# Writing a block-diagonal matmul operand with DMA instead of multiplies on Pool

**Profiler page.** The page is one execution under the profiler, slowest core; times in us unless marked ns, Lnnn a source line. Parts: engine busy times, 40 slices in busy tenths (PEclk is TensorE's granted clock), DMA queues, the critical chain, the costliest instruction groups (busy, mean ns, idle before and its releaser), DMA issues.

```text
span 1195.6 us, 22521 instructions
## 1 busy us (share of the span) xinstructions
PE 1044.4 (87%) x7798; PEld 738.6 (62%) x7798; DVE 550.0 (46%) x1274; ACT 245.3 (21%) x682; POOL 259.4 (22%) x248
## 2 busy tenths in 40 slices
PE   0137889898988988779999999999998889999998
PEld 0134656665665666534444555499998677777776
DVE  5985888888888888701002333422210112312111
ACT  3931222222222222200001111122112431001000
POOL 1043433344333344222332333310000000000000
PEclk9768999999999999979999999999999999999999
DMA  6226655556555565185443434173312530422321
GB/s 133 92 56 193 176 158 159 172 176 188 156 158 160 172 177 177 39 271 158 116 124 105 115 115 146 53 177 35 37 51 93 175 120 1 140 97 79 113 86 53
DMA packets 181191, 149.54 MB, mean 125 GB/s; under 512 B 117165, under 2 KB 145325, under 8 KB 181016
## 3 DMA queue, kind: packets, MB, share of 16 engines
q1 hardware_dynamic: 167816, 121.57, 36.5%
q0 software_dynamic: 7472, 26.88, 6.5%
q10 hardware_dynamic: 5856, 0.44, 0.3%
HBM read 117.27 MB, written 33.68 MB: 126 GB/s over the span
## 4 chain that ended last, share of the span: by engine, by line
PE 79%; DVE 10%; issue 5%; ACT 2%; DMA 2%; ACTq 1%; DVEq 0%; SPq 0%; POOL 0%; POOLq 0%
PE ps L987 26%; PE ps L968 20%; PE ps L859 13%; PE ps L875 10%; DVE ps L1276 2%; PE ps L1027 2%; PE ps L1083 2%; PE ps L941 1%; PE ps L1015 1%; PE ps L868 1%; DVE act L1292 1%; DVE w L1154 1%; ACT w L664 1%; DMA ruv<-k_pad 1%; PE ps L954 1%
## 5 line engine op out<-in xcount | busy, mean ns | idle before, releaser
L859 PE MATMUL ps<-ruv,act 128*128 128x136 bf16 x3072 | 215.3, 228 | 44.4 <-ACT w L664 43.4
L859 PEld LDWEIGHTS ps<-ruv,act 128*128 128x128 bf16 x3072 | 192.5, 101 | 93.6 <-ACT w L664 55.1
L968 PE MATMUL ps<-w,act 128*128 x544 | 240.7, 598 | 0.9 <-ACT act L728 0.8
L1276 DVE COPY_PREDICATED ps<-w,ps 128x384 f32<-128x384 uint8 (+7 forms) x768 | 210.0, 325 | 64.6 <-PE ps L859 56.4
L987 PE MATMUL ps<-mt,xs 128*128 128x512 f32 x768 | 184.4, 399 | 0.0
L968 PEld LDWEIGHTS ps<-w,act 128*128 128x128 f32 x544 | 102.5, 192 | 120.7 <-issue 120.7
L987 PEld LDWEIGHTS ps<-mt,xs 128*128 128x128 f32 x768 | 144.8, 189 | 36.5 <-issue 7.4
L534 POOL TENSOR_TENSOR ruv<-w,cst 128x408 bf16<-128x408 bf16 x128 | 118.1, 944 | 144.0 <-PE ps L859 93.4
L875 PE MATMUL ps<-ruv,w 128*32 128x512 f32 (+3 forms) x1536 | 142.7, 498 | 4.9 <-DMA ruv<-k_pad 4.9
L987 PE MATMUL ps<-w2t,xs 128*128 128x356 f32 (+1 forms) x864 | 140.6, 324 | 0.0
L987 PEld LDWEIGHTS ps<-w2t,xs 128*128 128x128 f32 x864 | 140.0, 188 | 0.5 <-issue 0.5
(11 more groups left out here) (201 smaller groups left out, 722.9 us busy)
## 6 DMA issues: line engine op xcount, KB each, us to landing
ruv<-k_pad SPq DMA_DIRECT2D x128, 256.0 KB, 3.8
act<-code_lo SPq DMA_DIRECT2D x128, 128.0 KB
act<-x_rows SPq DMA_DIRECT2D x32, 512.0 KB, 4.5
ruv<-sorted_rows SPq DMA_DIRECT2D x17, 520.0 KB, 3.5
w<-in_x SPq DMA_DIRECT2D x64, 128.0 KB, 4.3
out_rows<-act SPq DMA_DIRECT2D x16, 512.0 KB, 2.9
w<-in_L_ffn_W SPq DMA_DIRECT2D x8, 512.0 KB, 5.7
w<-in_L_cond_W SPq DMA_DIRECT2D x8, 512.0 KB, 7.1
```

What stands on the lines that cost most here:

```text
L859: mm = pe.matmul(ps[:, 2 + 2 * j + g, at:at + A17 * 8], oh[pr % 2][:, g, k * P:k * P + P], lb[pr % 2][:, g, part].rearrange("p o a -> p (o ...
L968: mm = pe.matmul(ps[:, bank, :], y_t[j % 2][:, k], w01[:, bass.ds(kind * (KC * L) + (L * k + TC * half), TC)], start=(k == 0), stop=(k == ...
L1276: ve.copy_predicated(rows[:, :, :, 0:w], m.unsqueeze(3).broadcast_to([P, 2, 8 * (end - first), w]), rows[:, :, :, w:2 * w]).then_inc(mux[s ...
```

**Old kernel.**

- median of 3 runs: 1199.18 us (1195.33 to 1200.19)
- profiled execution: 1197.46 us
- its span: 1195.6 us
- TensorE / VectorE / ScalarE / Pool busy, whole span: 1044.4 / 550.0 / 245.3 / 259.4 us
- the same from 200 to 300 us, in the quads: 88.8 / 85.2 / 22.5 / 40.1 us
- DMA share and rate from 200 to 300 us: 0.58, 172 GB/s
- L1310, compare to one-hot, 62 times: 108.5 us, mean 1750 ns
- L534, diagonal multiply, 128 times: 118.1 us, mean 944 ns
- L525, mask multiply, 16 times: 34.3 us, mean 2142 ns
- L859, lookup matmuls, 3072 times: 215.3 us busy, idle before them 44.4 us, most of it ended by L664
- DMA from issue to landing: Toeplitz rows 3.8 us, x 4.2 us, tables 4.2 us

**Reference program.**

```python
def _L0_cond_ref(u, length, log_dt, C, log_A_real, A_imag, D):      # one row of x per (batch, feature)
    mask = (jnp.arange(Lq) < length[:, None]).astype(u.dtype)
    u_m = u * mask[:, None, :]
    kernel = _get_kernel(log_dt, C, log_A_real, A_imag, Lq)
    y = irfft(rfft(u_m, n=2 * Lq) * rfft(kernel, n=2 * Lq))[..., :Lq]
    return (y + u_m * D[:, None]) * mask[:, None, :]

def _L0_ffn_ref(x, qweight, lut4, lut8, bias):                       # qweight (8, 1024, 32) int32, bit planes
    mask = jnp.linalg.norm(x, axis=-1) > 64.0
    w_l = dequant_kbit(qweight, lut4, 4)                             # w[o, i] = lut[o, code[o, i]]
    w_h = dequant_kbit(qweight, lut8, 8)
    return jnp.where(mask[..., None], x @ w_h.T, x @ w_l.T) + bias

x = x + _L0_ffn_ref(_L0_cond_ref(x, lengths, ...), qweight, lut4, lut8, bias)
x = x + _L1_ffn_ref(_L1_cond_ref(x, W, b, lora_A, lora_B, lora_ids), W, b, A, Bmat, LiMEs)
```

**Modification.** The tables are no longer multiplied onto the diagonal. `lb` becomes one buffer for all four pairs, zeroed once by Pool, and 16 DMA transfers a quad (8 for each half, one for each of 8 output rows of a group) write the tables from HBM to their places on the diagonal. Within a partition the order is now half, output row, pair, group, part, entry, so the operand of one matmul is 8 runs of 17 elements where it was 136 elements in a row. Pool keeps the mask multiply and the scatter. x of a quad comes in one transfer instead of 4, and each half of the Toeplitz rows in one instead of 4. Two small buffers (`junk`, the rows of the second layer's W) move to other places.

```diff
@@ -164,10 +164,8 @@
             "p (b g k o) -> p b g k o", b=4, g=8, k=KC)
         mask = w2b[:, 6656:7168].bitcast(BF16)
         mask_rev = w2b[:, 7168:7680].bitcast(BF16)
-        lp = w2b[:, 7680:7680 + 8 * LW // 2].bitcast(BF16).rearrange("p (g w) -> p g w", w=LW)
-        lb = [u[:, 512 * i:512 * i + 408].bitcast(BF16).rearrange("p (g s o a) -> p g s o a", g=2, s=3, o=8)
-              for i in range(2)]
-        junk = u[:, 1024:1536].bitcast(BF16)
+        lb = u[:, 0:NPAIR * 408].bitcast(BF16).rearrange("p (f o r g s a) -> p f o r g s a", f=2, r=2, g=2, o=8, s=3)
+        junk = ruv[:, 6 * L:6 * L + 512].bitcast(BF16)
         toe = r3[:, :].rearrange("p (h c) -> p h c", h=4)
         act_f = act[:, :, :].rearrange("p k t -> p (k t)")
         oh = [act_f[:, 16384 + 1024 * i:17408 + 1024 * i].bitcast(BF16).rearrange("p (g c) -> p g c", g=2)
@@ -255,8 +253,8 @@
         k_stored = sem("k_stored"); lo_stored = sem("lo_stored"); parts_stored = sem("parts_stored")
 
         xq_in = sem("xq_in"); toe_hi_in = sem("toe_hi_in"); toe_lo_in = sem("toe_lo_in")
-        conv_hi = sem("conv_hi"); rep_in = [sem("rep_in0"), sem("rep_in1")]; lp_in = sem("lp_in")
-        xm_done = sem("xm_done"); lb_done = sem("lb_done"); oh_done = sem("oh_done")
+        conv_hi = sem("conv_hi"); rep_in = [sem("rep_in0"), sem("rep_in1")]; lb_in = [sem("lb_in0"), sem("lb_in1")]
+        xm_done = sem("xm_done"); lb_zero = sem("lb_zero"); oh_done = sem("oh_done")
         px_full = sem("px_full"); px_free = sem("px_free"); conv_done = sem("conv_done"); ys_done = sem("ys_done")
         sq_done = sem("sq_done"); unit_done = sem("unit_done");
         mux = [sem("mux%d" % n) for n in range(4)]; mux_free = sem("mux_free"); bits_done = sem("bits_done")
@@ -313,7 +311,7 @@
             sp.dma_start(lut_in, a["L0_ffn_lut8"].rearrange("(o p) (a b) -> p o a b", p=P, a=16)).then_inc(lut_loaded, 16)
             sp.dma_start(lut4_in, a["L0_ffn_lut4"].rearrange("(o p) b -> p o b", p=P)).then_inc(lut_loaded, 16)
 
-            sp.dma_start(u[0:E, 0:L], a["L1_ffn_W"][0:E, :]).then_inc(aw_in, 16)
+            sp.dma_start(ruv[0:E, 6 * L:7 * L], a["L1_ffn_W"][0:E, :]).then_inc(aw_in, 16)
             sp.dma_start(aw[:, :, 0:R1_], a["L1_ffn_A"].rearrange("(k p) r -> p k r", p=P)).then_inc(aw_in, 16)
             sp.dma_start(lim_sb[0:E, 0:R1_], a["L1_ffn_LiMEs"]).then_inc(aw_in, 16)
             sp.dma_start(small[R1_:R1_ + E, 3:4], a["L1_ffn_b"][0:E].rearrange("(e one) -> e one", one=1)
@@ -329,15 +327,13 @@
             sp.wait_ge(masks_ready, 1)
             x_h = a["x"].rearrange("b h l -> h b l")
             lo_rep = bass.AP(code_lo.tensor, 0, [[64 * L, NQ], [8 * L, 8], [L, 8], [0, 16], [1, L]])
-            lp_src = lut_parts.rearrange("(q g o) (b w) -> q (o b) g w", q=NQ, g=8, w=LW)
+            lb_src = lut_parts.rearrange("(q f e o) (b w) -> q f o b e w", q=NQ, f=2, e=4, w=LW)
             toe_src = bass.AP(k_pad.tensor, 1, [[4 * KPAD, NQ], [1, P], [KPAD, 4], [1, L]])
 
             def quad_in(q, first):
 
                 sp.wait_ge(xm_done, q + 1)
-                for hh in range(4):
-                    sp.dma_start(xq[32 * hh:32 * hh + 32], x_h[bass.ds(q * 4 + hh, 1)].rearrange("h b l -> (h b) l")
-                                 ).then_inc(xq_in, 16)
+                sp.dma_start(xq, x_h[bass.ds(q * 4, 4)]).then_inc(xq_in, 16)
                 sp.wait_ge(lo_stored, 16)
 
                 def codes_in(half):
@@ -350,22 +346,34 @@
 
                 def toeplitz_in(part, sem_in, used):
                     sp.wait_ge(used, q + 1)
-                    for hh in range(4):
-                        sp.dma_start(toe[:, hh, 512 * part:512 * part + 512],
-                                     toe_src[bass.ds(q, 1), :, hh, 512 * part:512 * part + 512]).then_inc(sem_in, 16)
+                    sp.dma_start(toe[:, :, 512 * part:512 * part + 512],
+                                 toe_src[bass.ds(q, 1), :, :, 512 * part:512 * part + 512]
+                                 .rearrange("q p h l -> (q p) h l")).then_inc(sem_in, 16)
+
+                def tables_in(half):
+
+                    if first:
+                        sp.wait_ge(parts_stored, 16)
+                        sp.wait_ge(lb_zero, 1)
+                    else:
+                        sp.wait_ge(unit_done, q * 12 + 6 * half)
+                    for o in range(8):
+                        sp.dma_start(lb[16 * o:16 * o + 16, half, o].rearrange("b r g s a -> b (r g) (s a)"),
+                                     lb_src[bass.ds(q, 1), half, o].rearrange("q b e w -> (q b) e w")[:, :, 0:3 * A17]
+                                     ).then_inc(lb_in[half], 16)
 
                 codes_in(0)
                 if not first:
                     toeplitz_in(1, toe_hi_in, conv_hi)
                 codes_in(1)
-                sp.wait_ge(parts_stored, 16)
-                sp.wait_ge(lb_done, q * 4 + 4)
-                sp.sem_inc(held, 1)
-                sp.dma_start(lp, lp_src[bass.ds(q, 1)]).then_inc(lp_in, 16)
+                tables_in(0)
                 if first:
+                    tables_in(1)
                     sp.wait_ge(k_stored, 80)
                     toeplitz_in(1, toe_hi_in, conv_hi)
                 toeplitz_in(0, toe_lo_in, conv_done)
+                if not first:
+                    tables_in(1)
 
             quad_in(0, True)
             with sp.Fori(1, NQ) as q:
@@ -497,7 +505,7 @@
         @block.gpsimd
         def _(pl):
             pl.sem_inc(xm_done, 1)
-            pl.sem_inc(lb_done, 4)
+            pl.memset(u[:, 0:NPAIR * 408], 0.0).then_inc(lb_zero, 1)
             pl.memset(parts[:, :, :, 3 * A17:LW], 0.0).then_inc(pad_made, 1)
             pl.memset(zeros, 0.0).then_inc(pool, 1)
             pl.memset(d_col, 0.0).then_inc(pool, 1)
@@ -518,35 +526,26 @@
                 pl.indirect_dma_start(sorted_rows, bass.IndirectOffsetOnAxis(ap=slot[:, 0:1], axis=0), srow, None
                                       ).then_inc(scattered, 16)
 
-            def quad(q, first):
-
-                pl.wait_ge(xq_in, q * 64 + 64)
+            def masked(q):
+
+                pl.wait_ge(xq_in, q * 16 + 16)
                 pl.wait_ge(px_full, q * 2 + 2)
                 pl.tensor_tensor(xm.rearrange("p (c l) -> p c l", c=KC),
                                  xq.rearrange("p (c l) -> p c l", c=KC)[:, :, ::-1],
                                  mask_rev.rearrange("p (c l) -> p c l", c=KC), ALU.mult).then_inc(xm_done, 1)
-                pl.wait_ge(lp_in, q * 16 + 16)
-                for pr in range(NPAIR):
-                    if pr == 3 and not first:
-                        scatter(q - 1)
-                    pl.wait_ge(unit_done, q * 12 + 3 * pr + 3)
-                    for g in range(2):
-                        ins = pl.tensor_tensor(
-                            lb[pr % 2][:, g],
-                            lp[:, 2 * pr + g, 0:3 * A17].rearrange("p (s a) -> p s a", s=3).unsqueeze(2)
-                            .broadcast_to([P, 3, 8, A17]),
-                            cc(C_OWN, 8).unsqueeze(1).unsqueeze(3).broadcast_to([P, 3, 8, A17]), ALU.mult)
-                    ins.then_inc(lb_done, 1)
-
-            quad(0, True)
+
+            masked(0)
             pl.wait_ge(pe_k, 1)
             pl.memset(srow[:, L:ROW], 0.0).then_inc(fill_made, 1)
             pl.memset(fill[:, 0:ROW], 0.0).then_inc(fill_made, 1)
             pl.wait_ge(fill_made, 2)
             pl.wait_ge(sort_in, 16)
             pl.tensor_copy(fill[:, L:L + 2].bitcast(I32), sc[:, S_FILL:S_FILL + 2]).then_inc(fill_made, 1)
-            with pl.Fori(1, NQ) as q:
-                quad(q, False)
+            masked(1)
+            with pl.Fori(2, NQ) as q:
+                masked(q)
+                scatter(q - 2)
+            scatter(NQ - 2)
             scatter(NQ - 1)
             pl.wait_ge(slot_done, NQ + 1)
             pl.wait_ge(fill_made, 3)
@@ -824,7 +823,7 @@
             mm.then_inc(pe_dup, 1)
             pe.wait_ge(aw_in, 64)
             for k in range(KC):
-                pe.transpose(ps[:, 3, E * k:E * k + E], u[0:E, P * k:P * k + P], ident[0:E, 0:E])
+                pe.transpose(ps[:, 3, E * k:E * k + E], ruv[0:E, 6 * L + P * k:6 * L + P * k + P], ident[0:E, 0:E])
             pe.transpose(ps[0:R1_, 3, 64:72], lim_sb[0:E, 0:R1_], ident[0:E, 0:E]).then_inc(aw_full, 1)
             pe.wait_ge(act_id, 1)
             for k in range(KC):
@@ -849,7 +848,8 @@
                 pr, j = u // 3, u % 3
                 if j == 0:
                     pe.wait_ge(oh_done, q * 4 + pr + 5)
-                    pe.wait_ge(lb_done, q * 4 + pr + 5)
+                    if pr % 2 == 0:
+                        pe.wait_ge(lb_in[pr // 2], q * 128 + 128)
                 pe.wait_ge(mux_free, q * 12 + u + 1)
                 first, end = SPLITS[j]
                 for k in range(first, end):
@@ -857,7 +857,7 @@
                     for g in range(2):
                         for part in range(3):
```

(6 more changed lines are left out.)

**Effect.** New time over old: 1.0343, so slower.

The changed kernel takes 1240.12 us (median, 1239.32 to 1242.77), the kernel before 1198.32 us on the same chip: a ratio of 1.0343, 95% interval 1.0321 to 1.0364. It is 3.4% slower. The span of the profiled execution is 1241.0 us, against 1195.6 us.

A forecast was written before the change was run, and what follows sets the result against it. No single engine was full; the bank ring tying TensorE, VectorE and ScalarE bound the stage. A gain of 13 us from shorter TensorE waits, less 1 us for possibly late tables, gave 1187 us, 80% range 1170 to 1208.

The forecast's parts named there:

- The mask multiply starts when the transposes end: Pool, each quad: no longer queued behind the diagonal multiplies, the mask multiply meets the compare at the quad's start.
- Pool is not in that ring: TensorE, VectorE and ScalarE wait on each other through the banks; Pool does not, and hardly any TensorE wait ends with it.
- Compares fall to 1.28 us: VectorE's one-hot compares: two of four a quad fall to 1.28 us, saving 1.6 us of VectorE a quad.
- 0.9 us a quad reaches TensorE: Rather more than half of VectorE's 1.6 us saving shortens TensorE's waits: 15 x 0.9 = 13 us.
- The strided operand at today's rate: TensorE's small matmuls: the operand in 8 runs of 17 was expected to cost nothing extra; no row showed it.
- Tables may be just late: DMA queue: first half's last table issue ends at 319.8 to 323.3, some 3 us to land, next quad near 324.2; 1 us off.
- The way to the slower side that the prediction named: Table issues cost 0.8 us each or the strided operand slows matmuls: 16 x 1.3 = 21 us, 1220 us; chance of slower 0.25.

**Why the prediction was wrong.**

The prediction was 1187 us, faster; the kernel took 1240.12 us, slower.

**The main cause: x of a quad in one transfer.** With x put back to four transfers and all else as changed, the kernel took 1181.08 us, 59 us less. The source of the one transfer has the 4 features outermost, and mostly 4 of its packets were under way at a time, where up to 19 were before. It was used 8.8 to 13.0 us after its issue, with four transfers after about 4.15 us. With two transfers of 64 rows, and 2 outermost, 2 packets moved at a time and the kernel took 1312.07 us. So it is the outermost dimension and not the size that makes it slow; the Toeplitz rows in one transfer twice as large, 128 partitions outermost, kept mostly 15 to 17 packets moving and landed in 5.3 us once x was in four. The Trainium skill, page "DMA: Bandwidth & Descriptors", section "Why a DMA increments its semaphore by 16 and not by 1", states that the number of DMA engines is the largest up to 16 that divides the slowest dimension (other than 1) of both sides. By that rule it is 4, and 2 for the halves; the packet counts agree.

**How it reached the end.** In the new order Pool makes the mask of a quad first, which waits for x, and sends the scatter behind it; VectorE cannot write the next rows until the scatter has landed (43.1 us of waiting in all), and TensorE waits for VectorE. With the scatter put ahead of the mask, x still in one transfer, the kernel took 1212.57 us, 27.5 us less. The rest stayed since the scatter still landed late, in 6.6 us instead of 4.8, and VectorE waited up to 1.8 us a quad for it. x was in by then, but the Toeplitz rows queued behind it were not: 129 to 205 of their packets were under way while the scatter landed, where it was 0 to 17 with x in four transfers. That they are what slows the scatter is argued, not shown. Both edits together took 1183.55 us, so with x in four transfers Pool's order no longer matters. In the kernel before, x alone in one transfer cost 5.8 us, since it was issued 21 us ahead of its use.

**TensorE's clock.** From 300 to 400 us the mean granted clock was 0.91, against 0.97 before and 1.00 with x in four transfers. After a pause of 4.12 us the matmuls behind it ran at the lower level, 1.2 GHz, the 8 transposes of a quad in 1.90 us where they take 1.04. This adds to the loss; no run shows how much of the 59 us is due to it.

**"The mask multiply starts when the transposes end."** This was the step that failed. The prediction let x be there by then. In the changed kernel the mask multiply starts some 15 us after the transposes (322.50 + 12.69 = 335.19 against 317.68 + 1.90 = 319.58). x is issued about 3 us after them, as the second half of the tables stands ahead of it in the queue, and it is used 12.69 us after its issue in this quad. The landing of 4.2 us in the page was that of each of four transfers; the prediction gave the merged transfer no term of its own. With it fails "Pool is not in that ring": that is so in the kernel before, but after the change the mask's wait for x holds the scatter, and by it VectorE and TensorE. With x in four transfers the mask multiply still starts 7.9 us after the transposes, but nothing is held by it.

**"Compares fall to 1.28 us."** Right, and a little more came of it. In the kernel before two or three of the four compares of a quad took longer than 1.28 us (1.85 to 2.36), and all of them fell. With x in four transfers the mean is 1280 ns against 1750, as the mask multiply now starts when a compare is already under way (323.21 against 322.22) and the diagonal multiplies are gone. That is (1750 - 1280) x 62 = 29 us of VectorE. The Trainium skill, page "SBUF — State Buffer", section "SBUF: two separate sides", says that GpSimd and VectorE, where it runs in a mode with two ports, lock a shared pair of ports for a whole instruction, whichever starts first. The trace agrees roughly: in the kernel before, a compare that began 1.24 us before the end of Pool's mask multiply took 1.05 us longer. No run shows that it is this lock.

**"0.9 us a quad reaches TensorE", 13 us in all.** Too low. With x in four transfers the idle time before the lookup matmuls fell from 44.4 to 19.1 us, 25 us. The net came near by luck: a quad fell from 25.6 to 24.7 us, and the time by 16 us against the 12 forecast, because the dearer operand took part of it back.

**"The strided operand at today's rate."** Wrong, a term put at nothing: in the kernel before, the runs of 17 alone made a burst of 18 matmuls 1.36 us instead of 1.24 and the kernel 7 us slower.

**"Tables may be just late."** They were not. 8 issues took 3.8 to 4.2 us in most quads, each landed after 1.7 us instead of the 3 assumed, and TensorE waited for them 1.6 us in the whole execution. The way to the slower side that the prediction named had the right side and, but for the operand's few us, the wrong cause. Its sum is also not what its words say: 2 us a quad more than the gain would be 32 us, and the 21 us come of 1.3.

**What to carry to other kernels.**

When transfers are merged, look at what dimension comes outermost in the merged one, on both sides: four transfers of 32 rows, each spread wide, became one with 4 outermost, and a load of 512 KB went from 4 to about 11 us. A slow load harms little where it has slack (5.8 us here) and much where an in-order engine waits for it ahead of work that others need, so reread the order of waits on each engine for what a late arrival would hold back. Look also at what is queued behind the slow load: here those transfers came late too, and mending the order on Pool won back only half of the loss. And an operand written by DMA to suit the DMA is read by TensorE in that layout: price the shorter runs.

**What the runs showed of the hardware.**

- A transfer with an outermost dimension of 4 kept mostly 4 packets of 4 KB under way, with 2 it kept 2, and four transfers with 32 rows outermost kept 8 or more, up to 19; a second transfer of the same kind, issued right behind, did not widen it (two halves: 2 at once for 63.9 of 73.9 us).
- Such a transfer slows others that are spread wider. Beside 4 packets of x most often 12 packets of the next load moved, beside 2 most often 14, without x most often 16. With x in two halves, issuing four code transfers took 5.62 us instead of 3.2.
- A bf16 matmul operand of 136 columns in 8 runs of 17 elements, 204 apart, took 10% longer in bursts than in one run: 1.36 against 1.24 us for 18, at a mean granted clock of 0.99 and 0.97.
- A DMA of 16 partitions, 6.4 KB in 102-byte pieces, landed in 1.7 us (2.1 with x in four transfers) and cost the queue 0.48 to 0.52 us to issue.
